# Bias attention: weighted sums over one query tile or over two neighbouring ones, and the order of the query tiles

## The chip, the cores and the metric

One NeuronCore of one Trainium2 chip runs the whole program. The metric is the device time of one execution in microseconds (us), the median over several runs. Engines are named as in the profile: PE (TensorE matmul), PEld (its weight loads), DVE (VectorE), ACT (ScalarE), POOL (GpSimd), SP (SyncE, which issues the DMAs).

## The reference, cut to what matters

The layer is attention with rotary positions, a feed-forward block, attention with a relative position bias ("bias attention", the part that is changed), and the feed-forward block again, on x of 4 batches x 1024 tokens x 128 features in float32, each ahead of it normalised and added to x. Of the bias attention (16 heads of 64 features):

```
q, k, v = x @ Wq, x @ Wk, x @ Wv                    # per batch: 16 heads x 1024 x 64
logits = (q @ k.T + causal(-inf) + bias(i - j)) / 64
probs = softmax(logits)                             # 1024 x 1024, lower triangle
out = concat_heads(probs @ v) @ Wo + bo
```

Because of the causal mask, a query tile of 128 rows with number qt (0 to 7) has only the key blocks 0 to qt: its scores are (qt + 1) x 128 wide.

## The kernel before, in words

**Loops.** `bias_attention` works on pairs of heads: 8 pairs x 4 batches = 32 iterations (`ITERS`), each over the `NQ` = 8 query tiles of 128 rows. The program is written out for the first iteration, then a hardware loop runs 15 times over two iterations, then the last one is written out (`run`, line 1340). Every engine has its own instruction stream, in order, and they meet on semaphores.

**Order of the tiles.** `ORDER` (line 1231) is 7, 0, 6, 1, 5, 2, 4, 3: a step t of an iteration is about tile ORDER[t]. Long and short tiles alternate. All that follows is a pipeline around it:
- PE, step t (body, line 1624): scores of the tile two steps ahead (`scores`, L1596, both heads, after all maxima of the tile before it: line 1591, since there is one score area psS per head); a job before the transposes of a head where `JOB_AT` (line 1239) has one (positions 2t + h: 0, 1, 3, 5, 7, 9, 11, 13; six projections of the next iteration, L1572 and L1576, and two output projections of the iteration before, L1584); the transposes of the normalised probabilities of tile t, head 0 and head 1 (`transposed`, L1607), one for each key block; then the weighted sum of tile t - 1 (`product`, L1620): for each key block and head a matmul of 128 key rows, 64 columns of v as weights and 128 queries as moving operand. The two heads write to the upper and lower 64 partitions of psO. The sum of the last tile of an iteration is made in step 0 of the next.
- DVE, step t (body, line 1513): reciprocals of the sums of tile t + 1 (L1494); for each head the bias add and row maximum of tile t + 2 (`maximum`, L1486, one custom instruction over the tile's width, then the negation L1490), the sum of an output projection into yT (L1480), and its share of the copies of the transposes to SBUF (`evac`, L1504); then the copy of the weighted sum of tile t - 1 (`o_evac`, L1511).
- ACT, step t (body, line 1452): projections out of PSUM (L1432), its share of the transposes' copies (L1449), the exponentials of tile t + 2 (L1438).
- POOL: the division by the sums, tile t + 1 (L1406).

Transposes go in groups of up to four blocks into two PSUM banks psT in turn, the even groups copied by ACT and the odd ones by DVE. A tile of five to eight blocks has two groups for each head (four blocks for ACT, the rest for DVE); one of up to four blocks has one for each head (head 0 ACT, head 1 DVE).

**Buffers.** sc: 4 slots of scores and probabilities. pT: 2 buffers of transposed probabilities (2 heads x 8 blocks x 128 queries), in turn by tile. psO: four areas of 128 queries in one PSUM bank.

Of the kernel before, what the change touches and what calls it, by code (L numbers as in the profile page):

```python
# [20 lines left out]
P = 128  # L21
# [1209 lines left out]
ORDER = [7, 0, 6, 1, 5, 2, 4, 3]  # L1231
# [47 lines left out]
def bias_attention(nc, g, block, wq, wk, wv, wo, room, ffn1, f):  # L1279
# [6 lines left out]
    with ExitStack() as c:  # L1286
# [10 lines left out]
        pT = [sb(f"probsT{i}", [P, 2, NQ, P]) for i in range(2)]  # L1297
# [38 lines left out]
        def pv_free(i, t):  # L1336

            return max(0, NQ * i + t - 1) if isinstance(i, int) else i * NQ + (t - 1)
# [83 lines left out]
        def _(act):  # L1422
# [18 lines left out]
            def evac(i, t, h, mine=0):  # L1441
                g0 = GROUPS_BEFORE[t] + h * GROUPS[t]
                for q in range(GROUPS[t]):
                    if (g0 + q) % 2 != mine:
                        continue
                    nb = min(GROUP, ORDER[t] + 1 - q * GROUP)
                    act.wait_ge(t_done, i * NG + (g0 + q + 1))
                    act.wait_ge(pv_done, pv_free(i, t))
                    act.copy(pT[t % 2][:, h, q * GROUP:q * GROUP + nb, :].rearrange("p n q -> p (n q)"),  # L1449
                             psT[(g0 + q) % 2][:, 0:nb * P]).then_inc(t_out[mine], 1)  # L1450
# [24 lines left out]
        def _(dve):  # L1475
# [20 lines left out]
            def evac(i, t, h, mine=1):  # L1496
                g0 = GROUPS_BEFORE[t] + h * GROUPS[t]
                for q in range(GROUPS[t]):
                    if (g0 + q) % 2 != mine:
                        continue  # L1500
                    nb = min(GROUP, ORDER[t] + 1 - q * GROUP)
                    dve.wait_ge(t_done, i * NG + (g0 + q + 1))
                    dve.wait_ge(pv_done, pv_free(i, t))
                    dve.tensor_copy(pT[t % 2][:, h, q * GROUP:q * GROUP + nb, :].rearrange("p n q -> p (n q)"),  # L1504
                                    psT[(g0 + q) % 2][:, 0:nb * P]).then_inc(t_out[mine], 1)

            def o_evac(n, t, par):

                dve.wait_ge(pv_done, n + 1)
                qt = ORDER[t]  # L1510
                dve.tensor_copy(oT[par][:, qt * P:(qt + 1) * P], psO[:, (t % GROUP) * P:(t % GROUP + 1) * P]).then_inc(o_out, 1)  # L1511

            def body(i, par, first, ahead):
                base = jobs_before(i)
                jobs = jobs_of(first, ahead)
                for t in range(NQ):
# [15 lines left out]
                    if t > 0:  # L1532
                        o_evac(i * NQ + (t - 1), t - 1, par)
                    elif not first:
                        o_evac(i * NQ - 1, NQ - 1, 1 - par)
# [20 lines left out]
            o_evac(ITERS * NQ - 1, NQ - 1, (ITERS - 1) % 2)  # L1556
# [4 lines left out]
        def _(pe):  # L1561
# [17 lines left out]
            def out_job(i, par, half, count):  # L1579
                if half == 0:  # L1580
                    pe.wait_ge(wo_loaded, (i + 1) * 16)
                    pe.wait_ge(o_out, (i + 1) * NQ)
# [27 lines left out]
            def product(i, t, par, first):  # L1610

                done = GROUPS_BEFORE[t + 1]
                pe.wait_ge(t_out[0], i * (NG // 2) + (done + 1) // 2)
                pe.wait_ge(t_out[1], i * (NG // 2) + done // 2)
                if not (first and t == 0):
                    pe.wait_ge(o_out, i * NQ + t)
                at = (t % GROUP) * P
                for b in range(ORDER[t] + 1):
                    for h in range(2):
                        ins = pe.matmul(psO[h * HD_B:(h + 1) * HD_B, at:at + P], v[par][:, b, h * HD_B:(h + 1) * HD_B], pT[t % 2][:, h, b, :],  # L1620
                                        start=b == 0, stop=b == ORDER[t])
                ins.then_inc(pv_done, 1)

            def body(i, par, first, ahead):
                base = jobs_before(i)
                jobs = jobs_of(first, ahead)
                for t in range(NQ):
# [13 lines left out]
                    if t > 0:  # L1641
                        product(i, t - 1, par, first)
                    elif not first:
                        product(i - 1, NQ - 1, 1 - par, False)
# [15 lines left out]
            product(ITERS - 1, NQ - 1, (ITERS - 1) % 2, False)  # L1660
# [94 lines left out]
```

## Time and profile before

| | |
|---|---|
| median of 3 runs | 2013.19 us (2012.55 to 2015.38) |
| the profiled execution's own time | 2017.09 us |
| its span, first to last instruction | 2015.4 us |
| mean granted TensorE clock | 0.962 of 2.4 GHz |
| PE busy | 1856.8 us (92%) |
| DVE busy | 1392.6 us (69%) |
| ACT busy | 1146.2 us (57%) |
| POOL busy | 599.9 us (30%) |

The bias attention lies between about 774 and 1922 us of the span; ahead of it are the preparation, the rotary attention and the first feed-forward block, and behind it the second one. In a timeline row stand the start in us from the span's first instruction, the duration in us, engine, line, operation, output<-input and the number of merged instructions; in brackets the idle time before it and what ended it. A float32 matmul is recorded as two instructions, a transpose as one. Matmuls overlap in the records, so what one costs is best read from its start to the start of the next row.

### The profile page before, as it was taken

The numbers are of one execution on the slowest core, as the hardware profiler recorded it, in microseconds if no ns is written. First come the engines' busy times: TensorE is split into PE (matmuls) and PEld (weight loads), VectorE is DVE, ScalarE is ACT, GpSimd is POOL, SyncE is SP. The second block draws the span as 40 slices with busy tenths as digits, with TensorE's granted clock in tenths as the row PEclk, the third lists the DMA queues.
The fourth block names the chain that finished last, engine by engine and source line by source line (L and its number), as shares of the span: only waits on it lengthen the run. The fifth ranks groups of instructions, "written<-read, shape, count | busy, mean of one in ns | idle before, by whom it ended". The sixth has DMA issues, their size and how long they took to land.

```text
span 2015.4 us, 46823 instructions
## 1 busy us (share of the span) xinstructions
PE 1856.8 (92%) x13757; PEld 1066.2 (53%) x13817; DVE 1392.6 (69%) x4177; ACT 1146.2 (57%) x2639; POOL 599.9 (30%) x889
## 2 busy tenths in 40 slices
PE   5647999999997888999999999999999999999988
PEld 2313434443442344666666666666666666666643
DVE  6756878787882576667676676676676676676755
ACT  2204767676775435666565665666565666665622
POOL 6411222221222223333333333333333333333311
PEclk8757999999997999999999999999999999999989
DMA  4270111111111001101001010100101001010011
GB/s 114 87 114 30 50 45 32 50 38 37 49 39 47 27 37 52 42 22 41 23 23 41 21 42 21 35 28 21 42 21 36 28 21 42 21 40 23 23 35 44
DMA packets 60304, 79.90 MB, mean 40 GB/s; under 512 B 6985, under 2 KB 49753, under 8 KB 57557
## 3 DMA queue, kind: packets, MB, share of 16 engines
q1 hardware_dynamic: 59733, 77.16, 13.5%
q10 hardware_dynamic: 416, 1.25, 0.3%
q14 instruction: 127, 1.04, 0.2%
q8 instruction: 28, 0.46, 0.1%
HBM read 42.34 MB, written 11.53 MB: 27 GB/s over the span
## 4 chain that ended last, share of the span: by engine, by line
PE 46%; issue 8%; DVE 7%; ACT 1%; POOL 1%; DVEq 0%; POOLq 0%; ACTq 0%
PE ps L1596 13%; PE ps L1620 12%; PE ps L1607 11%; PE ps L1572 5%; DVE room L1486 4%; PE ps L1576 3%; PE ps L1584 2%; DVE probsT L1504 1%; ACT probsT L1449 0%; POOL x_normT L1004 0%; DVE b_neg_max L1490 0%; PE ps L1196 0%; PE ps L1200 0%; ACT room L1438 0%; DVE room L1080 0%
## 5 line engine op out<-in xcount | busy, mean ns | idle before, releaser
L1406 POOL TENSOR_SCALAR room<-room,b_rden 128x768 f32<-128x768 f32 (+7 forms) x512 | 375.0, 745 | 766.8 <-DVE b_rden L1494 766.8
L1486 DVE CUSTOM_DVE_ANT_0 room<-ps,band 128x768 f32<-128x768 f32 (+7 forms) x512 | 387.1, 756 | 170.1 <-PE ps L1596 145.5
L657 DVE TENSOR_REDUCE row_max<-ps 128x1 f32<-128x512 f32 (+4 forms) x768 | 375.7, 548 | 114.6 <-PE ps L727 103.4
L1438 ACT ACTIVATE room<-room,b_neg_max 128x768 f32<-128x768 f32 (+7 forms) x512 | 397.9, 777 | 84.6 <-DVE b_neg_max L1490 77.2
L613 ACT ACTIVATE probs<-ps 128x512 f32<-128x512 f32 (+3 forms) x768 | 324.0, 499 | 163.2 <-PE ps L737 162.0
L1607 PEld LDWEIGHTS ps<-identf,room 128*128 128x128 f32 x2304 | 262.3, 141 | 215.6 <-issue 116.6
L1607 PE MATMUL ps<-identf,room 128*128 128x128 f32 x2304 | 357.5, 280 | 14.0 <-DVE probsT L1504 11.8
L1449 ACT COPY probsT<-ps 128x512 f32<-128x512 f32 (+3 forms) x384 | 203.1, 529 | 275.5 <-PE ps L1607 275.4
L1596 PE MATMUL ps<-pair_qk 64*128 64x512 f32 (+3 forms) x1536 | 319.1, 520 | 6.4 <-DVE b_max L1486 4.1
L737 PE MATMUL ps<-stack 96*128 96x512 bf16 (+3 forms) x768 | 237.5, 336 | 15.3 <-ACT probs L613 11.1
L727 PE MATMUL ps<-stack 96*128 96x128 bf16 (+3 forms) x1152 | 230.4, 287 | 10.8 <-issue 5.8
L559 POOL TENSOR_SCALAR_AFFINE_SELECT probs<-probs 128x256 f32<-128x256 f32 x256 | 103.9, 406 | 425.7 <-ACT probs L613 422.8
L1504 DVE COPY probsT<-ps 128x512 f32<-128x512 f32 (+3 forms) x384 | 187.9, 489 | 16.8 <-PE ps L1607 10.8
L1596 PEld LDWEIGHTS ps<-pair_qk 64*128 64x128 f32 x1536 | 127.4, 186 | 114.3 <-issue 93.2
L753 PE MATMUL ps<-probs,v_unit 128*9 128x512 f32 (+3 forms) x1536 | 162.8, 496 | 0.4 <-POOL probs L559 0.4
L1620 PE MATMUL ps<-probsT,room 128*64 128x128 f32 x2304 | 155.0, 279 | 0.0
L1620 PE MATMUL ps<-probsT,pair_v 128*64 128x128 f32 x2304 | 154.1, 278 | 0.0
L737 PEld LDWEIGHTS ps<-stack 96*128 96x128 bf16 x768 | 73.0, 99 | 146.5 <-ACT probs L613 118.2
L727 PEld LDWEIGHTS ps<-stack 96*128 96x128 bf16 x1152 | 105.3, 102 | 74.6 <-DVE row_max L657 16.7
L1620 PEld LDWEIGHTS ps<-probsT,room 128*64 128x64 f32 x2304 | 123.9, 137 | 25.6 <-issue 23.8
L1572 PE MATMUL ps<-x_normT,w_pair 128*128 (+1 forms) x256 | 137.1, 619 | 0.0
L1620 PEld LDWEIGHTS ps<-probsT,pair_v 128*64 128x64 f32 x2304 | 123.1, 136 | 25.8 <-issue 23.4
(169 smaller groups left out, 1742.1 us busy)
## 6 DMA issues: line engine op xcount, KB each, us to landing
stack<-qk_parts_dram SPq DMA_DIRECT2D x108, 192.0 KB
batch_xT<-x_normT SPq DMA_DIRECT2D x33, 512.0 KB, 3.2
band<-bias_rows_dram SPq DMA_DIRECT2D x64, 128.0 KB, 2.1
qk_parts_dram<-room SPq DMA_DIRECT2D x8, 768.0 KB, 3.8
bias_rows_dram<-bias_rows SPq DMA_DIRECT2D x1, 3072.0 KB, 35.7
w_pair<-L_attn_b_Wq SPq DMA_DIRECT2D x33, 64.0 KB, 1.9
w_pair<-L_attn_b_Wk SPq DMA_DIRECT2D x33, 64.0 KB, 2.0
w_pair<-L_attn_b_Wv SPq DMA_DIRECT2D x33, 64.0 KB, 2.0
```

The costliest lines, as they stand in the source:

```text
L613: act.activation(pt[s % 3][:, h, off:CH], psS[(G4 * s + h) % RING][:, off:CH], ACT.Exp, scale=float(HD_A) ** -0.5).then_inc(exp_done, 1)
L657: ins = dve.reduce_max(mx[:, kind, h, qt:qt + tiles], src, AX.X)
L727: ins = pe.matmul(ps1[n % RING][:, col * P:(col + w) * P], q_side(i)[:, h, qt * P:(qt + 1) * P], k_side(i)[:, h, k0 * P:(k0 + w) * P], sta ...
L737: pe.matmul(psS[n % RING][:, off:CH], k_side(i)[:, h, kt * P:(kt + 1) * P], q_side(i)[:, h, qc * CH + off:(qc + 1) * CH], start=True, stop ...
L1406: pool.tensor_scalar(p, p, rden[:, t % SLOTS, h:h + 1], 1.0, ALU.mult, ALU.mult).then_inc(norm_done, 1)
L1438: act.activation(p, p, ACT.Exp, bias=mneg[:, t % SLOTS, h:h + 1], scale=1.0 / HD_B, accum_out=den[:, t % SLOTS, h:h + 1]).then_inc(exp_don ...
L1486: dve.tensor_tensor_reduce(out=sc[:, slot, h, 0:w], in0=psS[h][:, 0:w], in1=band[par][:, h, T - w:T], scale=1.0, scalar=LOW, op0=ALU.add, ...
L1504: dve.tensor_copy(pT[t % 2][:, h, q * GROUP:q * GROUP + nb, :].rearrange("p n q -> p (n q)"), psT[(g0 + q) % 2][:, 0:nb * P]).then_inc(t_o ...
L1572: ins = pe.matmul(dst, w3[:, k // 2, :], x, start=True, stop=True)
L1596: ins = pe.matmul(psS[h][:, lo:hi], qk[par][rows, 0, qt * P:(qt + 1) * P], qk[par][rows, 1, lo:hi], start=True, stop=True)
L1607: ins = pe.transpose(psT[n % 2][:, (b % GROUP) * P:(b % GROUP + 1) * P], sc[:, t % SLOTS, h, b * P:(b + 1) * P], g.identf[:, :])
L1620: ins = pe.matmul(psO[h * HD_B:(h + 1) * HD_B, at:at + P], v[par][:, b, h * HD_B:(h + 1) * HD_B], pT[t % 2][:, h, b, :], start=b == 0, sto ...
```

## The change

The order becomes 7, 6, 1, 0, 5, 4, 3, 2, so that the tiles at steps 2k and 2k + 1 are neighbours (a duo). A buffer of pT now holds both tiles of a duo, the two tiles' queries side by side for each key block, and is twice as large. The weighted sum is made once for a duo, at the end of step 2k + 2 (and step 0 of the next iteration for the last duo): for each key block that both tiles have, one matmul over 256 queries for each head, and for the last block, which only the longer tile has, one over 128. The copy of the sum is made once for a duo, 256 queries wide. psO is used as two areas of 256. The copies of the transposes write to rows of 128 with a step of 256. Nothing else moves: `JOB_AT`, the two-step lead of the scores, the slots and the copies' shares stay.

```
--- before.py
+++ after.py
@@ -1228,7 +1228,8 @@
 
 
 
-ORDER = [7, 0, 6, 1, 5, 2, 4, 3]
+ORDER = [7, 6, 1, 0, 5, 4, 3, 2]
+DUOS = NQ // 2
 SLOTS = 4
 GROUP = 4
 GROUPS = [-(-(qt + 1) // GROUP) for qt in ORDER]
@@ -1294,7 +1295,7 @@
         oT = [cut((SLOTS * 2 + i) * T, T) for i in range(2)]
         v = [sb("pair_v0", [P, NQ, P]), cut((SLOTS * 2 + 2) * T, T).rearrange("p (n d) -> p n d", n=NQ)]
         band = [sb(f"band{i}", [P, 2, T]) for i in range(2)]
-        pT = [sb(f"probsT{i}", [P, 2, NQ, P]) for i in range(2)]
+        pT = [sb(f"probsT{i}", [P, 2, NQ, 2, P]) for i in range(2)]
         mx = sb("b_max", [P, SLOTS, 2])
         mneg = sb("b_neg_max", [P, SLOTS, 2])
         den = sb("b_den", [P, SLOTS, 2])
@@ -1335,7 +1336,11 @@
 
         def pv_free(i, t):
 
-            return max(0, NQ * i + t - 1) if isinstance(i, int) else i * NQ + (t - 1)
+            return max(0, DUOS * i + t // 2 - 1) if isinstance(i, int) else i * DUOS + (t // 2 - 1)
+
+        def duo_side(t, h, lo, nb):
+
+            return pT[t // 2 % 2][:, h, lo:lo + nb, ORDER[t] % 2, :]
 
         def run(eng, body):
             body(0, 0, True, True)
@@ -1446,8 +1451,8 @@
                     nb = min(GROUP, ORDER[t] + 1 - q * GROUP)
                     act.wait_ge(t_done, i * NG + (g0 + q + 1))
                     act.wait_ge(pv_done, pv_free(i, t))
-                    act.copy(pT[t % 2][:, h, q * GROUP:q * GROUP + nb, :].rearrange("p n q -> p (n q)"),
-                             psT[(g0 + q) % 2][:, 0:nb * P]).then_inc(t_out[mine], 1)
+                    act.copy(duo_side(t, h, q * GROUP, nb),
+                             psT[(g0 + q) % 2][:, 0:nb * P].rearrange("p (n q) -> p n q", n=nb)).then_inc(t_out[mine], 1)
 
             def body(i, par, first, ahead):
                 base = jobs_before(i)
@@ -1501,14 +1506,14 @@
                     nb = min(GROUP, ORDER[t] + 1 - q * GROUP)
                     dve.wait_ge(t_done, i * NG + (g0 + q + 1))
                     dve.wait_ge(pv_done, pv_free(i, t))
-                    dve.tensor_copy(pT[t % 2][:, h, q * GROUP:q * GROUP + nb, :].rearrange("p n q -> p (n q)"),
-                                    psT[(g0 + q) % 2][:, 0:nb * P]).then_inc(t_out[mine], 1)
-
-            def o_evac(n, t, par):
+                    dve.tensor_copy(duo_side(t, h, q * GROUP, nb),
+                                    psT[(g0 + q) % 2][:, 0:nb * P].rearrange("p (n q) -> p n q", n=nb)).then_inc(t_out[mine], 1)
+
+            def o_evac(n, k, par):
 
                 dve.wait_ge(pv_done, n + 1)
-                qt = ORDER[t]
-                dve.tensor_copy(oT[par][:, qt * P:(qt + 1) * P], psO[:, (t % GROUP) * P:(t % GROUP + 1) * P]).then_inc(o_out, 1)
+                first = min(ORDER[2 * k:2 * k + 2])
+                dve.tensor_copy(oT[par][:, first * P:(first + 2) * P], psO[:, (k % 2) * 2 * P:(k % 2 + 1) * 2 * P]).then_inc(o_out, 1)
 
             def body(i, par, first, ahead):
                 base = jobs_before(i)
@@ -1529,10 +1534,10 @@
                             if k >= JOBS:
                                 y_out(i - 1, k - JOBS, base + n)
                         evac(i, t, h)
-                    if t > 0:
-                        o_evac(i * NQ + (t - 1), t - 1, par)
-                    elif not first:
-                        o_evac(i * NQ - 1, NQ - 1, 1 - par)
+                    if t % 2 == 0 and t > 0:
+                        o_evac(i * DUOS + (t // 2 - 1), t // 2 - 1, par)
+                    elif t == 0 and not first:
+                        o_evac(i * DUOS - 1, DUOS - 1, 1 - par)
                     if not ahead and t == NQ - 2:
                         front_vector_stream(dve, g, f, True)
 
@@ -1553,7 +1558,7 @@
                 reciprocal(h, 0, h)
             run(dve, body)
             front_vector_normal(dve, f)
-            o_evac(ITERS * NQ - 1, NQ - 1, (ITERS - 1) % 2)
+            o_evac(ITERS * DUOS - 1, DUOS - 1, (ITERS - 1) % 2)
             for h in range(2):
                 y_out(ITERS - 1, h, jobs_before(ITERS - 1) + 2 + h + 1)
 
@@ -1579,7 +1584,7 @@
             def out_job(i, par, half, count):
                 if half == 0:
                     pe.wait_ge(wo_loaded, (i + 1) * 16)
-                    pe.wait_ge(o_out, (i + 1) * NQ)
+                    pe.wait_ge(o_out, (i + 1) * DUOS)
                 pe.wait_ge(job_free, count)
                 pe.matmul(psJ, wo_p[:, :], oT[par][:, half * CH:(half + 1) * CH], start=True, stop=True).then_inc(job_mm, 1)
 
@@ -1607,18 +1612,22 @@
                         ins = pe.transpose(psT[n % 2][:, (b % GROUP) * P:(b % GROUP + 1) * P], sc[:, t % SLOTS, h, b * P:(b + 1) * P], g.identf[:, :])
                     ins.then_inc(t_done, 1)
 
-            def product(i, t, par, first):
-
-                done = GROUPS_BEFORE[t + 1]
+            def product(i, k, par, first):
+
+                done = GROUPS_BEFORE[2 * k + 2]
                 pe.wait_ge(t_out[0], i * (NG // 2) + (done + 1) // 2)
                 pe.wait_ge(t_out[1], i * (NG // 2) + done // 2)
-                if not (first and t == 0):
-                    pe.wait_ge(o_out, i * NQ + t)
-                at = (t % GROUP) * P
-                for b in range(ORDER[t] + 1):
+                if not (first and k < 2):
+                    pe.wait_ge(o_out, i * DUOS + (k - 1))
+                last = max(ORDER[2 * k:2 * k + 2])
+                at = (k % 2) * 2 * P
+                blocks = [0, last] + list(range(1, last))
+                for b in blocks:
+                    lo = P if b == last else 0
                     for h in range(2):
-                        ins = pe.matmul(psO[h * HD_B:(h + 1) * HD_B, at:at + P], v[par][:, b, h * HD_B:(h + 1) * HD_B], pT[t % 2][:, h, b, :],
-                                        start=b == 0, stop=b == ORDER[t])
+                        rows = slice(h * HD_B, (h + 1) * HD_B)
+                        ins = pe.matmul(psO[rows, at + lo:at + 2 * P], v[par][:, b, rows],
+                                        pT[k % 2][:, h, b, lo // P:2, :].rearrange("p s q -> p (s q)"), start=b == 0, stop=b == blocks[-1])
                 ins.then_inc(pv_done, 1)
 
             def body(i, par, first, ahead):
@@ -1638,10 +1647,10 @@
                             else:
                                 out_job(i - 1, 1 - par, k - JOBS, base + (n - 1))
                         transposed(i, t, h, first)
-                    if t > 0:
-                        product(i, t - 1, par, first)
-                    elif not first:
-                        product(i - 1, NQ - 1, 1 - par, False)
+                    if t % 2 == 0 and t > 0:
+                        product(i, t // 2 - 1, par, first)
+                    elif t == 0 and not first:
+                        product(i - 1, DUOS - 1, 1 - par, False)
                     if not ahead and t == NQ - 3:
                         pe.wait_ge(max_done, ITERS * TILES2)
                         front_tensor_att(pe, g, f)
@@ -1657,7 +1666,7 @@
                 scores(2 * t, t, 0, t == 0)
             run(pe, body)
             front_tensor_normal(pe, g, f)
-            product(ITERS - 1, NQ - 1, (ITERS - 1) % 2, False)
+            product(ITERS - 1, DUOS - 1, (ITERS - 1) % 2, False)
             for h in range(2):
                 out_job(ITERS - 1, (ITERS - 1) % 2, h, jobs_before(ITERS - 1) + 2 + h)
```

## Rows read from the trace of the kernel before

**Rows 1.** Busy time by engine, 200 us inside the bias attention (with instructions, clock, DMA share, GB/s).

```profile
1000.00:1200.00 200.00, 197.13 (x1651) 130.53 (x1651) 139.29 (x487) 123.29 (x283) 66.04 (x90) 1.00 0.08 27
```

**Rows 2.** Timeline of PE, steps 6, 7, 0 and 1 of an iteration.

```profile
1416.90 0.77 PE L1607 MATMUL ps<-identf,room 128*128 128x128 f32 x5
...
1418.36 0.91 PE L1607 MATMUL ps<-identf,room 128*128 128x128 f32 x5
1419.20 0.88 PE L1620 MATMUL ps<-probsT,room 128*64 128x128 f32 x12
1420.15 0.49 PE L1596 MATMUL ps<-pair_qk 64*128 64x128 f32 x4
1420.58 0.66 PE L1607 MATMUL ps<-identf,room 128*128 128x128 f32 x4
...
1421.94 1.31 PE L1620 MATMUL ps<-probsT,room 128*64 128x128 f32 x20
1423.19 1.77 PE L1596 MATMUL ps<-pair_qk 64*128 64x512 f32 x8
1424.89 1.13 PE L1572 MATMUL ps<-x_normT,w_pair 128*128 x2
1425.85 1.04 PE L1607 MATMUL ps<-identf,room 128*128 128x128 f32 x8
...
1428.71 1.09 PE L1620 MATMUL ps<-probsT,room 128*64 128x128 f32 x16
1429.73 0.70 PE L1596 MATMUL ps<-pair_qk 64*128 64x256 f32 x4
1430.37 0.33 PE L1607 MATMUL ps<-identf,room 128*128 128x128 f32 x1
1430.54 1.02 PE L1572 MATMUL ps<-x_normT,w_pair 128*128 x2
1431.40 0.27 PE L1607 MATMUL ps<-identf,room 128*128 128x128 f32 x1
1431.60 1.97 PE L1620 MATMUL ps<-probsT,pair_v 128*64 128x128 f32 x32
```

**Rows 3.** Timeline of DVE, the maxima of the 1024-wide tile.

```profile
1417.15 1.23 DVE L1486 CUSTOM_DVE_ANT_0 room<-ps,band 128x1024 f32<-128x1024 f32 x1 [1.64 <-PE ps L1596]
...
1418.42 0.15 DVE L1490 TENSOR_SCALAR b_neg_max<-b_max 128x1 f32<-128x1 f32 x1
1418.59 0.29 DVE L1504 COPY probsT<-ps 128x128 f32<-128x128 f32 x1
1418.86 1.23 DVE L1486 CUSTOM_DVE_ANT_0 room<-ps,band 128x1024 f32<-128x1024 f32 x1
```

**Rows 4.** Groups by line and shape, two iterations: busy us, mean ns, idle before.

```profile
L1406 POOL TENSOR_SCALAR room<-room,b_rden 128x1024 f32<-128x1024 f32 x4 | 4.4, 1118 | 9.4 <-DVE b_rden L1494 9.4
L1486 DVE CUSTOM_DVE_ANT_0 room<-ps,band 128x896 f32<-128x896 f32 x4 | 4.3, 1086 | 1.1 <-PE ps L1596 1.0
...
L1504 DVE COPY probsT<-ps 128x512 f32<-128x512 f32 x6 | 4.1, 692 | 0.7 <-PE ps L1607 0.6
...
L1486 DVE CUSTOM_DVE_ANT_0 room<-ps,band 128x640 f32<-128x640 f32 x4 | 3.3, 819 | 2.0 <-PE ps L1596 2.0
```

**Rows 5.** Timeline where the hardware loop turns: ACT, DVE, PE.

```profile
1461.39 0.59 ACT L1432 COPY pair_qk<-ps 128x512 f32<-128x512 f32 x1 [2.61 <-PE ps L1572]
1461.73 0.27 DVE L1494 RECIPROCAL b_rden<-b_den 128x1 f32<-128x1 f32 x2 [2.57 <-issue]
...
1464.21 0.66 PE L1607 MATMUL ps<-identf,room 128*128 128x128 f32 x4 [0.53 <-DVE probsT L1504]
```

**Rows 6.** Timeline of PE around the start of the bias attention.

```profile
765.77 0.66 PE L1182 MATMUL ps<-identf,room 128*128 128x128 f32 x4 [1.88 <-DVE room L1080]
...
778.95 0.80 PE L1596 MATMUL ps<-pair_qk 64*128 64x128 f32 x4 [3.06 <-DVE b_max L1486]
780.79 3.36 PE L1596 MATMUL ps<-pair_qk 64*128 64x512 f32 x8 [1.04 <-DVE b_max L1486]
```


## The prediction

> **What bounds the kernel now.** I read the stretches first, then the timeline of PE in one iteration, then DVE's beside it. Between 1000 and 1200 us PE is busy for 197 of 200 us at a granted clock of 1.00 (the upper level, 2.4 GHz), DVE for 139, ACT for 123 [rows 1]. So inside the bias attention PE's in-order stream is the path: what shortens it gains, and each wait in it costs in full. The timeline of PE [rows 2] gives what its parts take, from one start to the next: the scores of 896, 256 and 128 columns 1.70, 0.64 and 0.43 us; a job 0.86 to 0.96; one transpose 0.17 to 0.20, eight of them about 0.95; the weighted sum of four blocks 1.02, of eight 1.97 less about 0.07 of tail, 1.90. From four to eight is 0.22 us for a block (both heads), so a sum is 0.22 for each block and about 0.15 once.
>
> The waits it has today are small. The eight transposes of tile 3 (from 1420.58) take 1.36 instead of 0.93; the second five of tile 4 (1418.36) 0.84 instead of about 0.62; the sum of three blocks (1419.20) 0.95 instead of 0.81 [rows 2]. That is 0.79 us an iteration, all where DVE is late. Where the hardware loop turns, once in two iterations, DVE is silent for 2.57 us and ACT for 2.61 [rows 5]; the late DVE copy makes PE wait 0.53, with the refill 0.70.
>
> **The wait that decides.** The scores of a tile wait for both maxima of the tile before it. The chain from the end of a tile's scores to the next scores is shown for tile 7 [rows 2, 3]: scores end at 1416.90, DVE starts at 1417.15, the second maximum starts 1.71 later (1.23 of maximum, about 0.20 of negation, 0.29 of a copy in between) and takes 1.23, and PE starts at 1420.15, 0.06 behind it. With M for one maximum this is 0.52 + 2M, plus the copy if there is one: 2.98 + 0.29 = 3.27, measured 3.25. What PE has to do meanwhile is the rest of its step: jobs, transposes, weighted sum. Today long scores stand before a step's large rest (here 3.25 us, just short: this is the 0.14 above).
>
> **The change part by part.**
>
> (a) *Wide matmuls.* An iteration has 36 blocks to sum today, in 8 sums: 36 x 0.22 + 8 x 0.15 = 9.1 us. Afterwards 20 pairs of matmuls, 16 of them 256 wide, in 4 sums. Columns stay the same. The scores give the price of columns: 256 against 128 columns for both heads are 0.64 against 0.43, so 0.21 for 128 columns [rows 2]. So a block's 0.22 is nearly all columns, and a merge saves about 0.007: 16 merges 0.1 us. Four fixed parts of 0.15 less are 0.6, if the direct change from transposes to scores, which today's steady steps do not show, costs nothing more. Sum 0.7 an iteration, x 32 = -21 us. Bounds: 0 (that change costs as much as a sum's fixed part, and nothing is gained in the merges) and -1.3 (the same again in the merges, half of what would make a pair cost less than its columns). The Trainium skill (TensorEngine Tiling (Array Packing), Performance Considerations, Instruction Overhead) gives each matmul about 60 cycles of overhead; by that, 32 matmuls fewer at 2.4 GHz would be an estimated 0.8 us an iteration, 26 us in all, in place of my 0.1 for the merges. The step of 0.22 for a block against 0.21 for its columns speaks for the small figure.
>
> (b) *The copies.* Of the sums' copies (L1511) half remain, twice as wide: DVE is relieved a little, beside PE's work, taken at 0. The copies of the transposes write with a step. Taken as today's 0.69 for 512 columns [rows 4]; the upper bound is four separate copies of 0.29 [rows 3], 0.46 more, and it would be on PE's path only where DVE is late. No queue of DMAs is passed: SP's waits count jobs and maxima, and these keep their steps.
>
> (c) *The order.* What lies between a tile's scores and the next scores becomes uneven, for the weighted sums are in even steps only and the light tiles come in twos. A rest is its jobs (0.9 each), its transposes (0.11 each and 0.07 once for each head) and its sum, if it has one; in the chain M is 1.09 at 896 columns and less by 0.135 for each 128 fewer [rows 4], and DVE's copy for a long tile's head 0 (0.29 to 0.69) is counted. By step, the width just scored, PE's rest against the chain (us):
> - step 0, 256: two jobs, tile 7, sum of 4 blocks: 5.4 against 2.1. Step 1, 128: 2.6 against 1.7. Step 2, 768: 4.9 against 2.4. Step 4, 512: 3.1 against 2.3. Step 5, 384: 2.1 against 1.9. Step 6, 1024: 4.4 against 3.0. No wait, or one of a tenth.
> - step 3, 640: tile 0 has one transpose for each head, with a job between: 0.17 + 0.86 + 0.20 = 1.23 [rows 2], and no sum. The chain is 0.52 + 2 x 0.82 = 2.16. **Wait 0.9 us, 32 times: +29 us.**
> - step 7, 896: tile 2 has six transposes, no job (JOB_AT has no 14 or 15) and no sum: 0.75. The chain is 0.52 + 2 x 1.09 = 2.70, with nothing of DVE's in its way, since its last work before is the copy of the sum at the end of step 6, 1.70 earlier. **Wait 1.95 us, 31 times: +60 us.**
>
> Against it stand today's waits, which lose their cause: step 7's light transposes no longer meet a DVE that is late from the 1024-wide tile. -0.79 x 31 = -24 us.
>
> (d) *Where the loop turns.* PE now starts step 0's short scores just as the last maximum ends; call this 0. ACT ends its last exponential of step 7 at about 1.4 and, if silent for 2.61 [rows 5], frees the first job's PSUM area at 4.6. PE reaches the second job at 0.64 + 0.96 + 0.95 = 2.5. So it waits up to 2.1. If ACT is back earlier (its silence today ends just when it gets work, so 2.61 is an upper bound), DVE's silence alone still costs about 1.0 at tile 7's second bank. I take 1.6, between them: 15 x 1.6 = +24, less today's 15 x 0.70 = -10, so +14 us (bounds +5 and +21).
>
> (e) *Start and end.* The first iteration scores 7, 6, 1 instead of 7, 0, 6, each after the maxima of the one before, and nothing is beside it: one more chain of 2.7 less today's short one and its wait of 1.04 [rows 6]: +2 us. The small waits of steps 4 and 5: 0.1 x 32 = +3. The end has the last duo's sum of 1.7 instead of 1.0 exposed: inside the rounding.
>
> The other dependencies keep their cover: POOL's division takes 2 x 1.12 us for tile 7 (L1406, [rows 4]), and its transposes come at least 5 us after its reciprocals can start; a pT buffer is free two steps before it is written.
>
> **Sum:** -21 + 29 + 60 - 24 + 14 + 2 + 3 = +63 us on the profiled execution's 2017.1, 2080. Its time is 4 us above the median of the runs, 2013.2, so I put 2013.2 + 62 = **2075 us**.
>
> **The rivals.**
> 1. *The merges are worth far more than I think, and it gets faster.* If a block's 0.22 were set by its four weight loads and not by its columns, a 256-wide pair would cost 0.22, a duo's sum would halve, and an iteration save 9.1 - (20 x 0.22 + 0.6) = 4.1 us: 131 in place of 21, 1965 us. It turns to the fast side where a wide pair costs under about 0.31, for then 2.6 us an iteration are saved. Against it: the scores pay 0.21 for each 128 columns however many there are. Chance 4%.
> 2. *The clock falls too.* Behind an idle time of 3.06 and one of 1.04 at the start, the 896-wide scores lasted 3.36 instead of 1.77 [rows 2, 6]: granted clock at the lower level, 1.2 GHz. If the new idle time of 1.95 did this in each iteration, the scores, job and transposes behind it would cost about 2 us more: +62, 2137 us. Against it: after an idle time of 1.88 four transposes took 0.66 [rows 6], as in the loop [rows 2], and PE is busy on both sides of the new one. The Trainium skill (TensorE: Matmul & The Clock Gate, Why this matters for your kernels) warns of idle gaps between bursts for this. Chance 8%.
> 3. *The waits are absorbed.* If the old waits, the late DVE and the turn cost less than their bounds and the sums save the full 1.3, it is +32, 2045 us; to come out even, one of the two long waits would have to be missing, which means that DVE reads scores before they end, and no row shows that. Chance of landing within 0.2% (4 us, about what a measurement can tell from no change): 3%.
>
> **How the numbers follow.** My forecast, waits of about 2.85 us an iteration against a small gain in the sums, has 85%, rival 1 4%, rival 2 8%, rival 3's even case 3%. The unknown sizes are the gain in the sums (-20 to +21 us around mine), the turn (-9 to +7), the step in the copies (0 to +8): 2048 to 2104. Rival 2 lies above, rival 1 below, and both together are under 2 in 10. Faster by over 0.2% 0.04, within 0.2% 0.03, slower 0.93.
>
> **What would show it.** In the new trace: L1620 at 256 columns with about 0.43 from pair to pair; a wait of about 1.95 us ahead of the 256-wide scores (L1596), released by DVE's maximum, once an iteration, and one of about 0.9 ahead of the 512-wide ones; the doubled transposes of tile 3 gone; an iteration longer by about 1.9 us; once in two iterations a wait of 1 to 2 us ahead of the second job. The forecast is wrong if the wide pairs cost clearly less than 0.4, if no wait stands ahead of those two scores, or if the clock falls inside the loop.

## The result and the profile after

The changed kernel takes 2079.7 us in the median of four runs (2077.1 to 2084.1), the kernel before 2014.3 beside it: ratio 1.0324, 95% interval 1.0308 to 1.0341, so 3.2% slower. The profiled execution has a span of 2077.0 us, 61.6 more than that of before.

The stretch between 1000 and 1200 us by engine (columns as in [rows 1]):

```profile
1000.00:1200.00 200.00, 180.97 (x1208) 109.19 (x1204) 130.35 (x432) 117.80 (x265) 63.29 (x84) 1.00 0.09 28
```

PE is busy for 181 us of 200 instead of 197 [rows 1], at the same granted clock of 1.00. Nothing else is busier. In this stretch, then, PE waits more, and the work that it does is not slower. The view of waits says for what; the lines are engine, line, what it waited for, us in all, times, longest:

```profile
PE ps L1601 <- DVE b_max L1491: 95.6, 65, 3.0
...
PE ps L1612 <- DVE probsT L1509: 10.0, 11, 1.1
```

L1601 is the scores, L1491 the maximum (L1596 and L1486 before). PE's timeline, from step 6 of one iteration to step 4 of the next:

```profile
1411.01 2.60 PE L1629 MATMUL ps<-probsT,pair_v 128*64 128x256 f32 x24
1413.53 1.77 PE L1601 MATMUL ps<-pair_qk 64*128 64x512 f32 x8
1415.24 0.87 PE L1612 MATMUL ps<-identf,room 128*128 128x128 f32 x6
1418.03 0.70 PE L1601 MATMUL ps<-pair_qk 64*128 64x256 f32 x4 [1.92 <-DVE b_max L1491]
...
1421.52 0.60 PE L1612 MATMUL ps<-identf,room 128*128 128x128 f32 x4
1423.00 0.66 PE L1612 MATMUL ps<-identf,room 128*128 128x128 f32 x4 [0.88 <-DVE probsT L1509]
1423.58 1.73 PE L1629 MATMUL ps<-probsT,pair_v 128*64 128x256 f32 x16
1425.25 0.49 PE L1601 MATMUL ps<-pair_qk 64*128 64x128 f32 x4
...
1431.15 3.46 PE L1629 MATMUL ps<-probsT,room 128*64 128x256 f32 x32
1434.54 1.35 PE L1601 MATMUL ps<-pair_qk 64*128 64x512 f32 x8
1435.82 0.33 PE L1612 MATMUL ps<-identf,room 128*128 128x128 f32 x1
...
1438.08 1.13 PE L1601 MATMUL ps<-pair_qk 64*128 64x512 f32 x4 [0.93 <-DVE b_max L1491]
```

Two waits stand in every iteration. Behind the 896-wide scores (end 1415.24) PE has six transposes and then nothing until 1418.03. Behind the 640-wide ones (end 1435.82) it has a job and two transposes, and waits 0.93. The third, 0.88, is the one where the hardware loop turns, which it does 14 times, in every second iteration. The waits of before that [rows 2] show at tiles 4 and 3 are gone. The sums go from 1431.15 to 1434.54 for tiles 7 and 6, 3.39 us, and from 1411.01 to 1413.53 for 5 and 4, 2.52. DVE's timeline beside the first wait:

```profile
1415.49 1.09 DVE L1491 CUSTOM_DVE_ANT_0 room<-ps,band 128x896 f32<-128x896 f32 x1 [1.29 <-PE ps L1601]
...
1416.63 0.15 DVE L1495 TENSOR_SCALAR b_neg_max<-b_max 128x1 f32<-128x1 f32 x1
1416.88 1.09 DVE L1491 CUSTOM_DVE_ANT_0 room<-ps,band 128x896 f32<-128x896 f32 x1
...
1421.20 0.27 DVE L1499 RECIPROCAL b_rden<-b_den 128x1 f32<-128x1 f32 x2 [2.46 <-issue]
```

DVE was idle for 1.29 us before the first maximum, so it isn't overloaded. It is the length of the chain that PE waits for: 0.25 + 1.09 + 0.30 + 1.09 + 0.06 = 2.79 us. The last row is its silence where the loop turns.

The granted clock of 1.00 does not hold for the whole loop. Four times out of 31 it fell behind the wait for tile 6's maxima, at 854, 1343, 1643 and 1868 us. The timeline of PE at the second of them:

```profile
1342.68 1.22 PE L1601 MATMUL ps<-pair_qk 64*128 64x256 f32 x4 [1.92 <-DVE b_max L1491]
1343.84 2.07 PE L1577 MATMUL ps<-x_normT,w_pair 128*128 x2
```

and the same stretch by engine:

```profile
1342.60:1345.90 3.30, 3.21 (x7) 1.43 (x8) 0.74 (x4) 1.14 (x3) 0.00 (x0) 0.50 0.01 2
```

The granted clock is 0.50 there, the lower level; the scores take 1.22 us instead of 0.70 and the job 2.07 instead of 1.13. An iteration without a turn of the loop lasts 36.94 us, and 38.43 with such a fall; one with a turn lasts about 38.05, and about 38.4 with a fall, since PE then waits less for DVE. Together the four cost some 2.5 us. Why the other 27 waits, of 1.83 us in the first iteration and of 1.92 in the rest, had no such fall is open.

### The profile page after: what moved, and what is told of

It reads as the page before. It is cut to its first block, busy times and chain, and to the rows that moved or that the text cites. A ratio compares the mean times of both kernels' runs of the same rounds, so it can differ in the third digit from the quotient of the medians.

```text
span 2077.0 us, 42396 instructions
## 1 busy us (share of the span) xinstructions
PE 1834.2 (88%) x11769; PEld 987.6 (48%) x11769; DVE 1384.5 (67%) x4049; ACT 1153.4 (56%) x2639; POOL 603.1 (29%) x889
## 4 chain that ended last, share of the span: by engine, by line
PE 51%; DVE 8%; issue 4%; POOL 1%; ACT 0%; DVEq 0%; POOLq 0%; ACTq 0%
PE ps L1601 15%; PE ps L1629 13%; PE ps L1612 12%; DVE room L1491 6%; PE ps L1577 6%; PE ps L1589 3%; PE ps L1581 1%; DVE probsT L1509 0%; POOL x_normT L1004 0%; PE ps L1196 0%; PE ps L1200 0%; DVE room L1080 0%; DVE b_neg_max L1495 0%; PE ps L1215 0%; DVE b_max L1491 0%
## 5 line engine op out<-in xcount | busy, mean ns | idle before, releaser
L1491 DVE CUSTOM_DVE_ANT_0 room<-ps,band 128x768 f32<-128x768 f32 (+7 forms) x512 | 387.0, 756 | 132.2 <-PE ps L1601 114.8
L1601 PE MATMUL ps<-pair_qk 64*128 64x512 f32 (+3 forms) x1536 | 318.9, 520 | 95.6 <-DVE b_max L1491 95.6
L1612 PE MATMUL ps<-identf,room 128*128 128x128 f32 x2304 | 346.8, 280 | 12.3 <-DVE probsT L1509 10.0
L1601 PEld LDWEIGHTS ps<-pair_qk 64*128 64x128 f32 x1536 | 127.2, 186 | 224.8 <-issue 112.7
L1509 DVE COPY probsT<-ps 128x256 f32<-128x256 f32 (+3 forms) x384 | 188.1, 490 | 66.6 <-PE ps L1612 63.0
L1629 PE MATMUL ps<-probsT,room 128*64 128x256 f32 (+1 forms) x1280 | 140.1, 366 | 0.0
L1629 PE MATMUL ps<-probsT,pair_v 128*64 128x256 f32 (+1 forms) x1280 | 138.6, 363 | 0.0
L1499 DVE RECIPROCAL b_rden<-b_den 128x1 f32<-128x1 f32 x512 | 67.5, 154 | 101.9 <-ACT room L1443 63.8
L1516 DVE COPY room<-ps 128x256 f32<-128x256 f32 x128 | 54.1, 422 | 95.6 <-PE ps L1629 95.5
```

What stands on the lines that cost most here:

```text
L1491: dve.tensor_tensor_reduce(out=sc[:, slot, h, 0:w], in0=psS[h][:, 0:w], in1=band[par][:, h, T - w:T], scale=1.0, scalar=LOW, op0=ALU.add, ...
L1601: ins = pe.matmul(psS[h][:, lo:hi], qk[par][rows, 0, qt * P:(qt + 1) * P], qk[par][rows, 1, lo:hi], start=True, stop=True)
L1612: ins = pe.transpose(psT[n % 2][:, (b % GROUP) * P:(b % GROUP + 1) * P], sc[:, t % SLOTS, h, b * P:(b + 1) * P], g.identf[:, :])
L1629: ins = pe.matmul(psO[rows, at + lo:at + 2 * P], v[par][:, b, rows], pT[k % 2][:, h, b, lo // P:2, :].rearrange("p s q -> p (s q)"), start ...
```

## The experiments

All are compared with the kernel before, run on the same chip; 2080 us is the changed kernel. The edits are to the changed kernel unless said otherwise.

**Order alone.** The kernel before, only

```
-ORDER = [7, 0, 6, 1, 5, 2, 4, 3]
+ORDER = [7, 6, 1, 0, 5, 4, 3, 2]
```

> The kernel before (one sum for each tile, in the step after it) with the new order of the tiles alone. Theory (the time is lost in PE's waits for the maxima, in odd steps that have too little other work): the sums of single tiles still stand in every step, so step 3 keeps 1.23 + 0.59 = 1.82 us beside a chain of 2.26 and waits 0.4, and step 7 keeps 0.72 + 1.02 = 1.74 beside 2.79 and waits 1.05 (2.26 and 2.79 as the changed kernel's trace shows the chains); the old waits of 0.79 go. Some +0.9 us an iteration and +3 at the ends: about 2045 us. Rival (the time is lost in the wide matmuls or in the copies with a step, and the order is harmless): about 2014, as the kernel before. Second rival (the order alone does it all): about 2080.

Measured: 2051.0 us, ratio 1.0175 (1.0159 to 1.0191). PE's timeline has the same two waits, shorter because a sum of one tile stands in each step:

```profile
1443.79 0.70 PE L1596 MATMUL ps<-pair_qk 64*128 64x256 f32 x4 [0.89 <-DVE b_max L1486]
...
1462.07 1.13 PE L1596 MATMUL ps<-pair_qk 64*128 64x512 f32 x4 [0.34 <-DVE b_max L1486]
```

So about half of the loss comes from the order without any wide matmul or duo, and both rivals are out.

**Two narrow sums** in the place of a wide one, same steps, buffers and order:

```
-for b in [0, last] + list(range(1, last)):        # 256 or 128 queries
+for s in range(2):
+    for b in range(last + s):                     # 128 queries
```

> The changed kernel with the same order, duos, buffers and steps, but the sum of a duo made as two sums of 128 queries, one behind the other: 72 matmuls an iteration instead of 40, same columns. My price (a merge saves 0.007 us for a pair of heads, since columns set the time): 16 x 0.007 x 32 = +4 us, about 2084. Rival (each matmul has an overhead of its own of about 25 ns, 60 cycles): +26 us, about 2106. Second rival (weight loads and not columns set the time of a narrow pair): +100 us and more.

Measured: 2084.4 us, ratio 1.0335 (1.0320 to 1.0351) against 1.0324 for the wide ones. The difference of the ratios is 2 us; the intervals allow 9 at most, so 26 us or more are excluded. The sum of tiles 7 and 6 in PE's timeline:

```profile
1439.19 3.50 PE L1629 MATMUL ps<-probsT,room 128*64 128x128 f32 x60
```

The width of the matmuls neither costs nor brings anything that counts.

**Short maxima.** The maxima of tile 6 over 128 columns instead of 896. The kernel leaves out the bias add and the maximum over the other 768 columns, so its output is not the layer's:

```
+if t % NQ in (1, 3) and not (isinstance(n, int) and n < 2 * SLOTS):
+    w = P
```

> The changed kernel with the bias add and maximum of the tiles at places 1 and 3 of the order (numbers 6 and 0) cut to their last 128 columns, from the first iteration's end on; that part of the computation is left out. Theory: the chain behind the scores of tile 6 falls from 2.79 to 1.2 us (wait 2.07 to 0.5), and PE loses nothing else; tile 0 is 128 wide anyway. -1.6 us in 31 iterations: -49 us, about 2030. Rival (PE's wait there only takes the place of another one, for example behind ACT or POOL): a small change.

Measured: 2028.2 us, ratio 1.0073 (1.0055 to 1.0092), 51 us less. In PE's timeline the wait ahead of the 256-wide scores is 0.32 instead of 1.92, and the one of 0.93 stays:

```profile
1429.26 0.70 PE L1603 MATMUL ps<-pair_qk 64*128 64x256 f32 x4 [0.32 <-DVE b_max L1493]
```

This takes the chain itself away, with PE's stream as it was, so it is the chain that PE waited for.

**Sums split**, half of each duo's blocks in the even step, half in the odd one:

```
+SUM_FIRST = [4, 1, 3, 2]     # blocks of the duo's sum in step 2k + 2
...
+lo_part, hi_part = (0, SUM_FIRST[k]) if t % 2 == 0 else (SUM_FIRST[k], SUM_BLOCKS[k])
```

The copy of the sum follows the second part, and a sum now waits for the copy of the one before it (both areas of psO lie in one PSUM bank).

> The changed kernel with each duo's sum cut in two: about half of its blocks in the even step and the rest in the odd step behind it (4 of 8, 1 of 2, 3 of 6, 2 of 4 blocks first), and its copy after the second part. Theory: step 3 now has 1.8 us of sum beside its chain and its wait of 1.03 is gone; step 7 has 1.4 us and waits 0.65 instead of 2.07; the four cuts cost 0.15 each. Some -1.9 us an iteration: about 2020 us. Rival (the loss lies in the wide matmuls or the copies): the cuts alone count, about 2095.

Measured: 2017.9 us, ratio 1.0007 (0.9994 to 1.0020), 62 us less than the change. The wait behind the 640-wide scores is gone, the other is 0.47, as PE's timeline shows:

```profile
1424.56 0.70 PE L1605 MATMUL ps<-pair_qk 64*128 64x256 f32 x4 [0.47 <-DVE b_max L1493]
```

Nearly the whole loss is taken back by moving part of the sums by one step, though the same work is done in the same order of tiles.

**Jobs moved**:

```
-JOB_AT = {0: 0, 1: 1, 3: 2, 5: 3, 7: 4, 9: JOBS, 11: 5, 13: JOBS + 1}
+JOB_AT = {0: 0, 1: 1, 3: 2, 6: 3, 7: 4, 9: JOBS, 11: 5, 15: JOBS + 1}
```

> The changed kernel with two jobs moved into the steps that wait: the fourth projection from position 5 to 6 (step 2 to step 3) and the second output projection from 13 to 15 (step 6 to step 7). Theory (waits in steps 3 and 7): each job of 0.86 us is done inside a wait, which shrinks from 1.03 to about 0.2 and from 2.07 to about 1.2; the first job of the next iteration may wait 0.2 for the sum into yT, and where the loop turns DVE comes back about 0.5 later. Some -1.3 us an iteration, about 2040 us. Rival (the loss lies in the wide matmuls or the copies, which this does not touch): no change, about 2080.

Measured: 2063.3 us, ratio 1.0235 (1.0218 to 1.0251): 16 us less instead of 40. The direction is right, the size is not. PE's timeline says why, step 3 in the first two rows and the passage from step 7 to step 0 in the last two:

```profile
1429.92 1.13 PE L1577 MATMUL ps<-x_normT,w_pair 128*128 x2
...
1431.72 1.16 PE L1581 MATMUL ps<-w_pair,batch_xT 128*128 128x128 f32 x8 [0.56 <-ACT pair_qk L1437]
...
1450.11 0.70 PE L1601 MATMUL ps<-pair_qk 64*128 64x256 f32 x4 [1.06 <-DVE b_max L1491]
1451.20 1.12 PE L1577 MATMUL ps<-x_normT,w_pair 128*128 x2 [0.39 <-DVE att_bT L1485]
```

In step 3 two jobs now stand around a single transpose, and they share one PSUM area: the second waits 0.56 until ACT has copied the first. That step is then 3.0 us long beside a chain of 2.3, so the wait for the maxima was exchanged for one for ACT. Step 7 gained, less 0.39 at the next job.

**Turned order, sums placed and not.** Then I looked for an order that gives each chain enough work beside it:

```
-ORDER = [7, 6, 1, 0, 5, 4, 3, 2]
+ORDER = [3, 2, 7, 6, 1, 0, 5, 4]
+SUM_FIRST = [4, 4, 0, 0]     # sums in the even steps only: [4, 8, 2, 6]
```

> Duos in the order 3, 2, 7, 6, 1, 0, 5, 4, so that the widest scores come in steps 0 and 1, which have three jobs; and each duo's sum where a chain needs cover: that of 3, 2 whole in step 2, that of 7, 6 half in step 4 and half in step 5, that of 1, 0 in step 7, that of 5, 4 in step 1. Theory (what decides is the work that stands beside each chain of maxima): every rest is then about as long as its chain (2.9 against 3.1, 4.2 against 2.8, 3.1 against 2.5, 3.1 against 2.3, 2.3 against 2.4, 2.0 against 2.0), so an iteration is PE's work, 34.0 us, and waits of 0.2 to 0.4: about 1.2 us shorter than before. About 1978 us, ratio 0.98. Rival (wide sums in few steps cannot win, other waits take over): 2016 or more.

> The same turned order with every duo's sum whole in the even step, as in the change. Theory: step 1 scores 768 + 128 = 896 columns and has only tile 2 and one job beside it (1.67 against 2.79, wait 1.1), step 5 scores 640 and has 1.23 against 2.26 (wait 1.0): 2.1 more than the kernel with the sums placed, so about 36.0 us an iteration and 2028 us. Rival (the turned order alone is the gain): about 1980.

Measured: 2022.8 us, ratio 1.0033 (1.0022 to 1.0044), with the sums placed, 2083.6 and 1.0344 (1.0327 to 1.0361) with them in even steps. The 61 us between them are the placing, about what I expected (50). But both are 45 and 56 us slower than I had worked out: the waits for the maxima were gone in the first, and others had come up in their place, as PE's timeline of the first shows:

```profile
1423.71 0.77 PE L1616 MATMUL ps<-identf,room 128*128 128x128 f32 x5 [0.57 <-ACT probsT L1456]
...
1429.01 1.12 PE L1581 MATMUL ps<-x_normT,w_pair 128*128 x2 [0.33 <-ACT pair_qk L1439]
...
1466.89 1.77 PE L1605 MATMUL ps<-pair_qk 64*128 64x512 f32 x8 [0.99 <-DVE b_max L1493]
```

Tile 4 has no job between its two heads in step 7, so its second transposes wait for ACT to empty the bank; two jobs stand around a short transpose; and every second iteration DVE is back late where the loop turns. With the 0.99 in every second iteration that is some 1.4 us an iteration, 43 us.

**Jobs between the heads.** This mends the first two:

```
+JOB_AT = {0: 0, 2: 1, 5: 2, 7: 3, 8: 4, 10: JOBS, 13: 5, 15: JOBS + 1}
+SUM_FIRST = [4, 4, 2, 3]     # second kernel: [4, 4, 0, 3]
```

> The kernel with the turned order, its jobs placed anew (positions 0, 2, 5, 7, 8, 10, 13, 15, the second output projection last) so that one stands between the two heads of every long tile and no two stand around a short transpose; the sum of 5, 4 half in step 0 and half in step 1, that of 1, 0 in step 6. The turned kernel's trace shows waits of 0.57 at the second transposes of tile 4 (no job between its heads) and 0.33 at the second job (one PSUM area for jobs), 0.9 an iteration. Theory: they go, one cut costs 0.15, and where the loop turns DVE's late return costs about 1.3 instead of 1.0: -0.6 us an iteration, about 2004 us, ratio 0.994. Rival (a wait only moves on to the next engine): 2016 to 2023.

> The same with the sum of 1, 0 in step 7 instead of step 6, so that DVE's last instruction ahead of the turn is its copy. Theory: PE has 0.8 us more to do before the 1024-wide scores of the next iteration, DVE is back 0.4 us later; step 6 loses its cover (2.3 against 2.4, wait 0.1). Within 0.2% of the other, 2000 to 2006 us.

Measured: 1993.9 us, ratio **0.9888** (0.9873 to 0.9904), and 2005.5, 0.9945 (0.9933 to 0.9957). The first beats both the kernel before and the changed one, and by more than I expected. Its timeline in an iteration without a turn has no wait at all from the 1024-wide scores at 1408.11 to the next ones at 1442.35, 34.24 us. At the turn PE has one:

```profile
1442.35 1.99 PE L1605 MATMUL ps<-pair_qk 64*128 64x512 f32 x8
1444.26 1.13 PE L1581 MATMUL ps<-x_normT,w_pair 128*128 x2
...
1448.89 1.77 PE L1605 MATMUL ps<-pair_qk 64*128 64x512 f32 x8 [1.39 <-DVE b_max L1493]
```

and DVE's timeline beside it shows the silence that delays the first maximum. It starts 1.82 us behind the end of its scores (1444.26) instead of the 0.25 of an undisturbed chain, so it is late by about 1.6, and PE waits 1.39:

```profile
1442.97 0.28 DVE L1511 COPY probsT<-ps 128x128 f32<-128x128 f32 x1
1445.72 0.27 DVE L1501 RECIPROCAL b_rden<-b_den 128x1 f32<-128x1 f32 x2 [2.47 <-issue]
1446.08 1.23 DVE L1493 CUSTOM_DVE_ANT_0 room<-ps,band 128x1024 f32<-128x1024 f32 x1
```

The second kernel I misjudged: its wait at this turn is 1.67, since DVE's last instruction is now the copy of the late sum and its silence begins there, and every second step 7 has another wait of 0.24.

**The same with narrow sums**:

> The kernel with the turned order and new places for jobs and sums (ratio 0.9888), each duo's sum made as two sums of 128 queries instead of wide matmuls, at the same places. Theory (the gain is the placing, a merge is worth 0.007 us): 16 x 0.007 x 32 = +4 us, about 1998, still faster than before. Rival (the wide matmuls carry the gain): 2014 or more.

Measured: 1996.3 us, ratio 0.9907 (0.9893 to 0.9921), as expected. So the gain over the kernel before does not need the wide matmuls: the two ratios lie 4 us apart, and their intervals overlap. How much of it each of the rest has (the new order, four sums in place of eight, the places of sums and jobs) was not tried on its own.

**The turn of the loop.** The turned kernel with a loop of six iterations, and the best one with a loop of four:

```
-with eng.Fori(0, (ITERS - 2) // 2) as n:
-    for k in range(2):
+with eng.Fori(0, (ITERS - 2) // 6) as n:        # second kernel: (ITERS - 4) // 4, and two more behind
+    for k in range(6):
```

> The kernel with the turned order and placed sums, its hardware loop running 5 times over six iterations instead of 15 times over two. Theory (DVE is silent for 2.5 us only where the loop turns): 10 silences fewer; each costs PE about 0.4 us here, so -4 us; if it costs as in the changed kernel (1.1) up to -11 us. Rival (the silence is the fetching of code and comes anyway, or more often with three times the code): no change or slower.

> The same kernel with wide matmuls, its hardware loop running 7 times over four iterations, with two more iterations written out behind it. Where the loop turns DVE's silence made PE wait 1.4 us (15 times); 8 turns fewer are -11 us, about 1983. Rival (as with the loop of six, where PE itself was silent for 2.8 at each of the 4 turns recorded, once its own code for a round was longer): 7 x 2.8 = 20 less 11, +8 us, about 2002.

Measured: 2028.6 us and 1.0077 (1.0059 to 1.0096) beside 1.0033 for the loop of two; 2003.3 us and 0.9950 (0.9934 to 0.9966) beside 0.9888. Both are slower, as the rival has it. The view of waits of the loop of four:

```profile
PE ps L1607 <- issue: 17.8, 6, 3.1
DVE b_rden L1503 <- issue: 16.5, 6, 2.8
```

DVE's silences fall from 14 to 6, but now PE too is silent for up to 3.1 us at each turn, which it was not with a loop of two. The loop of six has the same: 11.3 us in 4 such waits of PE. PE's own silences alone don't explain the loss, though: 17.8 us in 6 of them stand in place of 14 waits of about 1.4, some 19. What comes on top is the clock, as PE's timeline of the loop of four shows at the second turn (first two rows) and at the fourth:

```profile
1095.73 3.78 PE L1607 MATMUL ps<-pair_qk 64*128 64x512 f32 x8 [3.08 <-issue]
1099.45 2.07 PE L1583 MATMUL ps<-x_normT,w_pair 128*128 x2
...
1380.13 1.99 PE L1607 MATMUL ps<-pair_qk 64*128 64x512 f32 x8 [2.79 <-issue]
```

Behind the three silences of 3.05 to 3.08 us these scores took 2.66 to 3.78 us, as the clock fell to its lower level; behind the three of 2.79 to 2.95 they took 1.99. From the scores to the sum that follows, the first three take 6 us more in all. In the loop of six, three of the four turns show the same, 5 us in all, behind 2.74 to 2.92 us. The runs of the loop of four also spread with the clock, from 1996.1 us at a mean granted clock of 0.962 to 2011.8 at 0.956. So the rival's total came out, and its sum did not: it took 11 us for the turns saved and nothing for the clock. That the round of four has become too long for something that PE's short round fits in is my guess; no run shows what.

## Why the prediction held, and where its steps missed

The forecast was 2075 us, between 2048 and 2104; 2079.7 were measured. (The three unknown sizes added up give a slightly wider range than the stated one, 2046 to 2111.) In the profiled executions it was +63, and the spans differ by 61.6.

**(a) The sums, -21 us.** Right. The four sums take 3.39 + 0.80 + 2.52 + 1.67 = 8.38 us. Before, four of the eight stand in [rows 2], and these are the others, in PE's timeline of the kernel before, each about 0.07 shorter from start to start:

```profile
1402.19 0.44 PE L1620 MATMUL ps<-probsT,room 128*64 128x128 f32 x4
...
1404.89 1.75 PE L1620 MATMUL ps<-probsT,room 128*64 128x128 f32 x28
...
1410.17 0.66 PE L1620 MATMUL ps<-probsT,room 128*64 128x128 f32 x8
...
1413.52 1.53 PE L1620 MATMUL ps<-probsT,room 128*64 128x128 f32 x24
```

All eight, without the wait of 0.14, are 9.08 us. That is -0.70 in 32 iterations, -22 us. The direct change from transposes to scores costs nothing extra: seven transposes take 0.86 to the start of the scores, as they did ahead of a sum. The narrow sums settle the merges: 2 us by the ratios, and 0.1 an iteration from start to start in the trace (8.47 against 8.38), as worked out. The Trainium skill (TensorEngine Tiling (Array Packing), Performance Considerations, Instruction Overhead) gives each matmul an overhead of about 60 cycles, an estimated 26 us here. The trace disagrees with that for back-to-back float32 matmuls of 128 columns.

**(c) The two waits, +29 and +60 us.** Right in place and mechanism, as the short maxima and the split sums show, and a little short: the chains are 2.26 and 2.79 us, not 2.16 and 2.70. My 0.52 came from a chain with a copy between the two maxima; without one the second maximum starts 0.10 later behind the negation. That makes 1.03 x 32 = 33 and about 2.05 x 31 = 64 us. The old waits of 0.79 went, -24.

**(d) The turn, +14 us.** Too high. I took ACT to be silent for up to 2.61 us. It was not, as its own timeline at the turn shows:

```profile
1419.15 0.19 ACT L1443 ACTIVATION_READ_ACCUMULATOR room<-room,b_neg_max 128x1 f32 x1
1419.83 0.59 ACT L1437 COPY pair_qk<-ps 128x512 f32<-128x512 f32 x1 [0.49 <-PE ps L1577]
```

It was back after 0.49, when its work came; in [rows 5] it had only had nothing to do. DVE's silence is real and sets the lower bound that I gave: the second half of tile 7's transposes and the wait ahead of it take 2.06 us instead of an undisturbed 0.97. Over the whole loop an iteration with a turn is 1.12 us longer than one without (the three with a fall of the clock left out), against 0.73 before. The loop also turns 14 times and not 15: 0.39 x 14 = +5. And PE waits at the second half of the transposes; at the second job, where I had the wait, there is none.

**(e) The ends, +2 and inside the rounding.** Mis-sized at the end. The last iteration, from its 1024-wide scores to the first transposes of the next block, went from 48.99 to 55.36 us, 4.5 more than the 1.9 that each iteration costs. These rows are of the changed kernel's PE, at the end of the attention:

```profile
1978.61 1.12 PE L935 MATMUL ps<-identf,x_normT 128*128 128x128 f32 x4 [5.15 <-DVE x_normT L914]
1979.66 3.25 PE L1629 MATMUL ps<-probsT,room 128*64 128x256 f32 x16
1983.48 2.04 PE L1589 MATMUL ps<-room,wo_pair 128*128 128x512 f32 x2 [0.57 <-issue]
```

and the same place in the kernel before:

```profile
1919.36 1.12 PE L935 MATMUL ps<-identf,x_normT 128*128 128x128 f32 x4 [3.56 <-DVE x_normT L914]
1920.40 1.98 PE L1620 MATMUL ps<-probsT,room 128*64 128x128 f32 x16
1922.82 2.04 PE L1584 MATMUL ps<-room,wo_pair 128*128 128x512 f32 x2 [0.44 <-issue]
```

DVE starts the next block's norm only behind the copy of the sum of 5 and 4, which ends late, so PE is idle for 5.15 us (3.56 before): 1.6. Behind this idle time the clock is at its lower level in both kernels, and the last sum, which is longer now, pays more for it: 3.82 us from start to start instead of 1.67 in the loop, before 2.42 instead of 1.02, so 0.75 more. I had counted only the 0.7 us more of its own work at the upper level. The wait for the maxima of tile 5 is 1.74 in the last iteration, which has no job beside it, instead of 0.93: 0.8. The remaining 1.3 is in small waits that I have not split.

**The sum.** -22 + 33 + 64 - 24 + 5 + 4.5 and 2.5 for the four falls of the clock make 63 us inside the attention. Measured are 29 iterations at 37.57 instead of 35.69 (+54.6), +1.5 in the first two and +6.4 in the last, 62.5, and -0.9 outside the attention. The turn was 9 too high and the two waits 8 too low; the 5 us that I gave to the start and to small waits in steps 4 and 5 did not come, and the end and the clock, which I had at nothing, brought 7. That these cancel is luck: the total is better than its parts. The two waits, which carry the result, are no luck.

**The rivals.** Nothing absorbed the two waits. The merges are worth nothing like 131 us (narrow sums). The fall of the clock happened, but rarely: behind 4 of the 31 waits, and for 2.5 us in all instead of 62. By my own sign (the clock falls inside the loop) this part of the forecast was wrong: I had priced the rival only as a fall in every iteration. The clock also fell behind the 5.15 us at the end, and behind 3.56 in the kernel before. The Trainium skill (TensorE: Matmul & The Clock Gate, Why this matters for your kernels) warns of idle gaps between bursts for this. The traces agree that it can happen; in 27 of 31 cases it did not. And the copies with a step cost nothing: 128x512 takes 0.69 us in the groups of the changed kernel, two iterations, as in [rows 4]:

```profile
L1509 DVE COPY probsT<-ps 128x512 f32<-128x512 f32 x6 | 4.1, 688 | 1.4 <-PE ps L1612 1.4
```

## What to carry to other kernels

- Where an in-order engine waits for a chain on others, lay the work that it has between the two ends of the chain in a row beside the chain's length, step by step. Gathering small pieces into one larger piece keeps the sum and empties some rows: here 0.7 us of overhead saved an iteration opened 3 us of waits.
- Before a large regrouping is judged, try its work at other places. The same duos with sums and jobs placed to fit gave 0.989 where the change gave 1.032.
- A gap closed for one resource is filled by the next: jobs need distance from each other (one PSUM area), and the two heads of a long tile need a job between them (two banks). Price these too when a chain's wait is filled.
- Before an idle time is called harmless to the clock, go through all its occurrences: one iteration here shows no fall of the clock, and four others, with the same wait, do.

## What the runs showed of the hardware

- Where the hardware loop turns, DVE was silent in every kernel, whatever its last instruction: 2.3 to 2.8 us in the mean of each kernel with a round of two iterations, 2.75 with four and 3.0 with six. PE was not with a round of two, but by 2.7 to 3.1 us with rounds of four and six.
- The same idle time of PE, 1.92 us (once 1.83) behind six transposes, left the clock at the upper level (1.00) in 27 of 31 cases and brought it to the lower one (0.50 at 1343 us) for some 3 us in 4. In the loops of four and six it fell behind 6 of 10 silences of 2.7 to 3.1 us.
- For a pair of float32 matmuls on the two halves of the columns (128 x 64 weights each) the number of instructions hardly counts: the sum of tiles 7 and 6 lasts 3.46 us in 16 wide matmuls and 3.50 us in 30 narrow ones.
